# Feed-forward chunks of two consecutive tiles across layer ends, 15 in place of 18, in a six-layer local-attention kernel

**Profiler page.** How to read it: one execution, slowest core, us unless ns; L and a number is a source line. 1 busy time by engine, 2 the same in 40 slices (tenths; PEclk the granted TensorE clock), 3 DMA queues, 4 the chain that set the end, 5 groups by cost and what they waited for, 6 DMA issues and landing times. The chain is left out here.

```text
span 712.7 us, 19638 instructions; the slowest of 8 cores (700.4 to 712.7 us)
## 1 busy us (share of the span) xinstructions
PE 631.9 (89%) x6948; PEld 525.9 (74%) x6948; DVE 618.7 (87%) x2538; ACT 577.0 (81%) x1761; POOL 535.3 (75%) x593
## 2 busy tenths in 40 slices
PE   5568999999999999889989889989889989899984
PEld 5346788888777778677878777878677878778863
DVE  3687999888999988899988999998999998989845
ACT  1336788888988979888979888989888989999981
POOL 1457898688779878779878779878779877779621
PEclk9756888888999999999999999999999999999995
DMA  6520200100121100111100111100110000000000
GB/s 179 155 56 2 53 24 1 46 1 2 34 45 33 46 2 2 34 32 46 46 2 2 35 31 47 41 7 3 35 31 3 1 3 1 3 1 2 3 1 19
DMA packets 31446, 19.82 MB, mean 28 GB/s; under 512 B 10358, under 2 KB 30452, under 8 KB 31348
## 3 DMA queue, kind: packets, MB, share of 16 engines
q1 hardware_dynamic: 31348, 18.56, 9.6%
HBM read 18.23 MB, written 0.33 MB: 26 GB/s over the span
## 5 line engine op out<-in xcount | busy, mean ns | idle before, releaser
L947 PE MATMUL bank<-wqkv_hi,xw 128*128 128x512 f32 x720 | 228.0, 359 | 48.9 <-DVE rot_memory L651 43.3
L876 ACT ACTIVATE probs<-scores,nbias,rnorm 128x96 f32<-128x96 f32 x480 | 218.2, 464 | 4.4 <-DVE nbias L603 4.0
L734 POOL TENSOR_TENSOR rnorm<-sumsq,half_neg 128x8 f32<-128x8 f32 x120 | 202.0, 1684 | 0.0
L947 PEld LDWEIGHTS bank<-wqkv_hi,xw 128*128 128x128 f32 x720 | 123.6, 179 | 82.2 <-issue 38.3
L712 POOL TENSOR_TENSOR probs<-probs,rsum 128x384 f32<-128x384 f32 x120 | 100.2, 835 | 97.3 <-DVE rsum L566 96.8
L827 ACT ACTIVATE square<-bank 128x512 f32<-128x512 f32 x120 | 71.5, 596 | 72.2 <-PE bank L947 71.6
L947 PE MATMUL bank<-wqkv_lo,xw 128*128 128x512 f32 x360 | 118.8, 330 | 0.0
L725 POOL TENSOR_TENSOR rot_memory<-rot_memory 128x256 f32<-128x256 f32 x120 | 91.1, 759 | 11.7 <-DVE rot_memory L651 11.7
L561 DVE TENSOR_REDUCE sumsq<-square 128x8 f32<-128x512 f32 x120 | 81.9, 683 | 16.2 <-ACT square L827 14.5
L876 ACT ACTIVATION_READ_ACCUMULATOR probs<-scores,nbias,rnorm 128x1 f32 x480 | 94.4, 197 | 0.0
L583 DVE CUSTOM_DVE_ANT_0 scores<-bank,masks 128x96 f32<-128x96 f32 x480 | 91.3, 244 | 0.7 <-PE bank L1062 0.7
(11 more groups left out here) (107 smaller groups left out, 1232.7 us busy)
## 6 DMA issues: line engine op xcount, KB each, us to landing
wqkv<-in_Wqkv SPq DMA_DIRECT2D x24, 384.0 KB, 4.1
wo<-in_Wo SPq DMA_DIRECT2D x6, 512.0 KB, 4.0
w<-in_W SPq DMA_DIRECT2D x6, 341.0 KB
w<-in_W SPq DMA_DIRECT2D x6, 128.0 KB
rotary_sb<-in_rotary SPq DMA_DIRECT2D x1, 640.0 KB, 5.8
resid<-in_x SPq DMA_DIRECT2D x2, 256.0 KB, 4.6
fcols<-in_b SPq DMA_DIRECT2D x30, 0.5 KB
out_x<-xn SPq DMA_DIRECT2D x2, 128.0 KB, 2.0
```

Source lines behind the costliest of these rows:

```text
L734: pool.tensor_tensor(rnorm[:, u % NORM_RING, :], sumsq[:, r, 1, :], half_neg[:, 0:2 * QH], ALU.pow).then_inc(rnorm_done, 1)
L876: last = act.activation(probs[:, u % PROB_RING, h, :], scores[:, u % SCORE_RING, h, :], ACT.Exp, bias=nbias[:, u % SCORE_RING, h:h + 1], s ...
L947: last = pe.matmul(dst, xw[:, g % 2, part, window], w[:, l % 2, j, columns].rearrange("p a n -> p (a n)"), start=(i == 0), stop=(i == 2))
```

**Old kernel.**

| | value |
|---|---|
| timed, median of 3 | 710.05 us (709.84 to 711.04) |
| profiled execution, slowest core (core 2), span | 712.7 us |
| spans of the 8 cores in it | 700.4 to 712.7 us |
| its own device time | none on record beside the span |
| PE busy | 631.9 us (89%) |
| VectorE (DVE) busy | 618.7 us (87%) |
| ScalarE (ACT) busy | 577.0 us (81%) |
| GpSimd (POOL) busy | 535.3 us (75%) |
| table loads on ACT | x17 at the gelu line and x16 at the exponentials, 1283 ns each |
| mean granted TensorE clock, core 2 | 0.923 |

**Task.**

```python
x = x + layernorm(linear_attention(layernorm(x)))      # once, before the layers
y = layernorm(x)
for i in range(6):                                      # DEPTH
    y = attn_layer(shift_tokens(y), ...) + y            # 16 heads of 64, windows of 32 tokens
    y = ffn_layer(shift_tokens(y), ...) + y             # layer norm, W1 (128 -> 2*341), gelu gate, W2
x = x + layernorm(y)

def ffn_layer(x, g, bln, W1, b1, W2, b2):
    xn = (x - mean) / sqrt(var + 1e-5) * g + bln
    a, gate = split(xn @ W1 + b1)
    return a * gelu(gate) @ W2 + b2
```

**Change tried.** The feed-forward runs in 15 chunks of exactly two consecutive tiles, counted through all layers, so chunks 2, 7 and 12 take the last tile of one layer and the first of the next. `chunk_pieces` gives a chunk's parts by layer: each operation that reads a layer's weights or vectors (scale, up, gelu, gating, down, residual) is issued once per part. Chunks start every 8 slots. The last chunk has two tiles and uses the same banks as the others. The output is stored in pieces of 1, 2 and 2 tiles instead of 2, 2 and 1. The multiplication of the seam column of Y moves from POOL to DVE; the slots of weight casts, splits, tables and windows get one list for even and one for odd layers.

```diff
-WINDOW_SLOTS = (3, 2, 3, 2, 2)
+WINDOW_SLOTS = (2, 3)
...
-CHUNKS = [range(0, 2), range(2, 4), range(4, 5)]
-NCH = len(CHUNKS)
+FTT = 2
+FT = FTT * P
+CHUNKS = DEPTH * TILES // FTT
+RESULTS = [range(0, 1), range(1, 3), range(3, 5)]
+def chunk_pieces(f):
+    pieces = []
+    for i in range(FTT):
+        l, t = divmod(FTT * f + i, TILES)
+        if pieces and pieces[-1][0] == l:
+            pieces[-1][3] += P
+        else:
+            pieces.append([l, t * P, i * P, P])
+    return pieces
...
 def chunk_slot(f):
-    l, c = divmod(f, NCH)
-    return l * UL + (CHUNKS[c][-1] + 1) * QUADS - 1 + (Y_LAG if f == DEPTH * NCH - 1 else YW_LAG)
+    return (FTT * f + FTT) * QUADS - 1 + (Y_LAG if f == CHUNKS - 1 else YW_LAG)
...
-    ("straighten", (4, 7, 11)), ("transpose", (5, 8, 11)), ("stats", (7, 8, 12)), ("sum", (8, 8, 12)))}
+    ("straighten", (2, 5, 11)), ("transpose", (3, 6, 11)), ("stats", (4, 7, 12)), ("sum", (5, 7, 12)))}
...
-        ROUND_SLOTS = (1, 2, 5, 6, 9, 9, 12, 13, 14, 14, 17, 17)
-        SPLIT_SLOTS = (6, 6, 6, 6, 10, 10, 14, 15, 18, 18, 18, 18)
-        W1_SLOTS = (2, 6)
-        TABLE_SLOTS = (10, 12, 13, 14, 17)
+        ROUND_SLOTS = ((1, 2, 2, 2, 9, 10, 10, 10, 17, 18, 18, 18), (5, 6, 6, 6, 6, 6, 13, 14, 14, 14, 14, 14))
+        SPLIT_SLOTS = ((2, 2, 2, 2, 10, 10, 10, 10, 18, 18, 18, 18), (6, 6, 6, 6, 6, 7, 14, 14, 14, 14, 14, 15))
+        W1_SLOTS = ((2, 10), (5, 6))
+        TABLE_SLOTS = ((9, 10, 10, 17, 18), (13, 13, 14, 14, 15))
...
@@ residual
-                for side in range(2):
+                for l, c, a, n in chunk_pieces(f):
+                    for side in range(2):
...
@@ write_y
+                if g % TILES == 0:
+                    dve.wait_ge(y_written, g + 1)
+                    column = Y[:, SEAM:SEAM + 1]
+                    dve.tensor_tensor(column, column, seam[:], ALU.mult).then_inc(y_seam, 1)
...
@@ gpsimd
-                if (u := unit(n, YW_LAG)) is not None and u % UL == QUADS - 1:
-                    pool.wait_ge(y_written, u // QUADS + 1)
-                    column = Y[:, SEAM:SEAM + 1]
-                    pool.tensor_tensor(column, column, seam[:], ALU.mult).then_inc(y_seam, 1)
...
@@ gelu
-                act.activation(gate[0:cn, k, 0:w], src, ACT.Gelu,
-                               bias=fcols[0:cn, l % 2, 3 + CH + k:4 + CH + k]).then_inc(gelu_done, 1)
+                for l, _, a, w in chunk_pieces(f):
+                    last = act.activation(gate[0:cn, k, a:a + w], src[:, a:a + w], ACT.Gelu,
+                                          bias=fcols[0:cn, l % 2, 3 + CH + k:4 + CH + k])
+                last.then_inc(gelu_done, 1)
...
@@ up
                 def part(dst, c, cn):
-                    for i, (w, side) in enumerate(((w1_hi, fxn_hi), (w1_lo, fxn_hi), (w1_hi, fxn_lo))):
-                        last = pe.matmul(dst[0:cn], w[:, l % 2, c:c + cn], side[:, 0:n], start=(i == 0), stop=(i == 2))
+                    for l, _, a, n in chunk_pieces(f):
+                        for i, (w, side) in enumerate(((w1_hi, fxn_hi), (w1_lo, fxn_hi), (w1_hi, fxn_lo))):
+                            last = pe.matmul(dst[0:cn, a:a + n], w[:, l % 2, c:c + cn], side[:, a:a + n],
+                                             start=(i == 0), stop=(i == 2))
```

More of the change, by code:

```diff
@@ L57, with chunk_of, last_layer, chunks_through @@
 V_RING, ROT_RING, NORM_RING, Q_RING, SCORE_RING, PROB_RING, PT_RING, O_RING = 7, 3, 5, 2, 2, 3, 2, 2
-CHUNKS = [range(0, 2), range(2, 4), range(4, 5)]
-NCH = len(CHUNKS)
-FT = max(len(c) for c in CHUNKS) * P
-FTT = FT // P
+FTT = 2
+FT = FTT * P
+CHUNKS = DEPTH * TILES // FTT
+assert CHUNKS * FTT == DEPTH * TILES
+RESULTS = [range(0, 1), range(1, 3), range(3, 5)]
+def chunk_of(g):
+    return g // FTT
+def chunk_pieces(f):
[7 more added lines that the diff above has]
+    return pieces
+def last_layer(f):
+    return chunk_pieces(f)[-1][0]
+def chunks_through(l):
+    return chunk_of(l * TILES + TILES - 1) + 1 if l >= 0 else 0
 def chunk_slot(f):
-    l, c = divmod(f, NCH)
-    return l * UL + (CHUNKS[c][-1] + 1) * QUADS - 1 + (Y_LAG if f == DEPTH * NCH - 1 else YW_LAG)
-CHUNK_AT = {chunk_slot(f): f for f in range(DEPTH * NCH)}
+    return (FTT * f + FTT) * QUADS - 1 + (Y_LAG if f == CHUNKS - 1 else YW_LAG)
+CHUNK_AT = {chunk_slot(f): f for f in range(CHUNKS)}
 RESULT_SLOTS = {stage: [UNITS + n for n in slots] for stage, slots in (
-    ("straighten", (4, 7, 11)), ("transpose", (5, 8, 11)), ("stats", (7, 8, 12)), ("sum", (8, 8, 12)))}
+    ("straighten", (2, 5, 11)), ("transpose", (3, 6, 11)), ("stats", (4, 7, 12)), ("sum", (5, 7, 12)))}
 SLOTS = RESULT_SLOTS["sum"][-1] + 1
-def chunk_of_tile(t):
-    return next(c for c, tiles in enumerate(CHUNKS) if t in tiles)
 def kernel_program(nc, x, wkv_t, bkv, wq_t, bq, gn_w, gn_b, wo_t, bo,
@@ L219, in kernel_program @@
         PIECES = QUADS * 3
-        ROUND_SLOTS = (1, 2, 5, 6, 9, 9, 12, 13, 14, 14, 17, 17)
-        SPLIT_SLOTS = (6, 6, 6, 6, 10, 10, 14, 15, 18, 18, 18, 18)
-        W1_SLOTS = (2, 6)
-        TABLE_SLOTS = (10, 12, 13, 14, 17)
+        ROUND_SLOTS = ((1, 2, 2, 2, 9, 10, 10, 10, 17, 18, 18, 18), (5, 6, 6, 6, 6, 6, 13, 14, 14, 14, 14, 14))
+        SPLIT_SLOTS = ((2, 2, 2, 2, 10, 10, 10, 10, 18, 18, 18, 18), (6, 6, 6, 6, 6, 7, 14, 14, 14, 14, 14, 15))
+        W1_SLOTS = ((2, 10), (5, 6))
+        TABLE_SLOTS = ((9, 10, 10, 17, 18), (13, 13, 14, 14, 15))
         SCALAR_O = (0, 1, 2)
         def pieces(n, slots):
-            return [divmod(i, 3) for i, slot in enumerate(slots) if slot == n % UL]
+            return [divmod(i, 3) for i, slot in enumerate(slots[n // UL % 2]) if slot == n % UL]
         def wait(eng, semaphore, count):
@@ L259, in result @@
             return next((c for c, slot in enumerate(RESULT_SLOTS[stage]) if slot == n), None)
-        def f_ps(f):
-            return F_PS if f < DEPTH * NCH - 1 else S_PS
         def squares_first(n):
             return chunk(n, 4) is not None
-        def chunk_columns(f):
-            tiles = CHUNKS[f % NCH]
-            return tiles[0] * P, len(tiles)
         LN_CALLS = {"x": 0, ("out", 0): 2, ("x1", 0): 3, ("out", 1): 4, ("x1", 1): 5} | {
-            ("final", c): 6 + c for c in range(NCH)}
+            ("final", c): 6 + c for c in range(len(RESULTS))}
         WHOLE = [range(0, 4), range(4, ALL_TILES)]
@@ L322, in _ @@
                 wait(sp, w1_split, l)
-                wait(sp, x_ready, (l - 1) * NCH)
+                wait(sp, x_ready, chunks_through(l - 2))
                 for dst, src in (
@@ L336, in _ @@
                                      col(b1[l, side * HID + c0:side * HID + c0 + cn])).then_inc(ffn_in, 16)
-            for c, tiles in enumerate(CHUNKS):
+            for c, tiles in enumerate(RESULTS):
                 sp.wait_ge(z_out, c + 1)
@@ L384, in round_w1 @@
                 dve.wait_ge(ffn_in, (l + 1) * NFFN * 16)
-                wait(dve, up_done, (l - 1) * NCH * CH)
+                wait(dve, up_done, chunks_through(l - 2) * CH)
                 dve.tensor_copy(w1_hi[:, l % 2], w1[:]).then_inc(w1_high, 1)
@@ L482, in stats @@
             def stats(f):
-                _, tiles = chunk_columns(f)
                 dve.wait_ge(ft_done, f + 1)
-                for i in range(tiles):
-                    last = dve.bn_stats(fstat[:, i, :], f_ps(f)[0][:, i * P:(i + 1) * P])
+                for i in range(FTT):
+                    last = dve.bn_stats(fstat[:, i, :], F_PS[0][:, i * P:(i + 1) * P])
                 last.then_inc(fstat_done, 1)
                 dve.wait_ge(fstat_done, f + 1)
-                for i in range(tiles):
+                for i in range(FTT):
                     last = dve.bn_aggr(fmv[:, i, :], fstat[:, i, :])
@@ L492, in stats @@
                 dve.wait_ge(faggr_done, f + 1)
-                dve.tensor_scalar(fvar[:, 0:tiles], fmv[:, 0:tiles, 1], EPS, None, ALU.add).then_inc(eps_done, 1)
+                dve.tensor_scalar(fvar[:], fmv[:, :, 1], EPS, None, ALU.add).then_inc(eps_done, 1)
             def normalize(f):
-                _, tiles = chunk_columns(f)
                 dve.wait_ge(frs_done, f + 1)
-                for i in range(tiles):
-                    last = dve.tensor_scalar(fnorm[:, i, :], f_ps(f)[0][:, i * P:(i + 1) * P],
+                for i in range(FTT):
+                    last = dve.tensor_scalar(fnorm[:, i, :], F_PS[0][:, i * P:(i + 1) * P],
                                              fmv[:, i, 0:1], frs[:, i:i + 1], ALU.subtract, ALU.mult)
@@ L503, in gated @@
             def gated(f, k):
-                l, (c0, cn), n = f // NCH, HCH[k], chunk_columns(f)[1] * P
+                c0, cn = HCH[k]
                 dve.wait_ge(gelu_done, f * CH + k + 1)
                 dve.wait_ge(up_done, f * CH + (2 if k < 2 else CH))
[L508 to L511, removed]
+                value = F_PS[1][0:cn, k * FT:(k + 1) * FT] if k < 2 else F_PS[0][0:cn, FT:2 * FT]
@@ L513, in residual @@
+                for l, _, a, n in chunk_pieces(f):
```

(67 more changed lines are left out.)

42 lines of the change are left out of this document (17 added, 25 removed).

**After the run.** Slower: a run takes 2.3% more time than it did.

| | before | after |
|---|---|---|
| timed, median | 710.05 us (709.84 to 711.04) | 727.22 us (724.13 to 728.31) |
| ratio | | 1.0231, 95% interval 1.0205 to 1.0257 |
| profiled execution: slowest core's span | 712.7 us | 726.4 us (device time 728.2 us) |
| spans of the 8 cores | 700.4 to 712.7 | 714.8 to 726.4 |
| start of slot 20, median core | 139.3 | 141.0 |

The change made the kernel 17 us slower. In some executions of any of these kernels the cores of one die run at a lower clock than the others and the time is longer; ratios and ranges leave such executions out. Low-clock time is worked out from the granted clock of each slot: 2 x (1 - PEclk) x the slot's length, since the lower of the two levels (1.2 GHz) is half of the upper (2.4 GHz). Between median cores 1.8 us were lost before slot 20, 6.8 in slots 20 to 118 and 5.2 in the end, 13.8 in all.

A forecast was written before the change was run, and what follows sets the result against it. It held that no engine had much to spare in the layers, with PE, VectorE and ScalarE limiting in turn. Layers about 2 us shorter and the end 3 us shorter gave 710 - 2 - 3 = 705 us, range 697 to 714.

The forecast's parts named there:

- the other side: Layers, slower case: straddling pieces and packed casts delay the next projection 3 us in most odd-layer chunk periods; 714 us; slower 0.24.
- 15 x 43.1 = 646 us against 6 x 108.6 = 651 us: Layers: 120 slots at 43.1 us per 8 slots, against six old stretches of 108.6 us; 5 us less.
- A slot with a residual takes 7.17 us ... three such slots go away: Layers: three residual slots, VectorE busy 6.94 of 7.17 us, go away with two table loads each; supports the 5 us less.
- Regular slots for casts should give 1 or 2 us back: Layers: placing the casts in regular slots gains 1 or 2 us.
- 1 to 2 us each, 4 us together: Three chunks across layer ends: 21 more matmuls and narrower gelu, gating and residual operations cost 4 us together.
- the seam column on VectorE: Layers: the seam column's work on VectorE adds under 1 us.
- That is 3 us more: End: one chunk removes a wait of about 4 us, less 1 us for two-tile widths and output; 3 us gained.

**Why the prediction was wrong.**

The prediction was 705 us, faster, within 697 to 714; the measured time was 727.2, slower by 17 us. For the other side it had named one way, at 714 us: pieces of the straddling chunks and casts packed into the gelu slots would hold up the next projection by 3 us. It had the place right and the price wrong. The longest such wait did grow, from 1.9 to 3.7 us, but over slots 20 to 118 these waits came to about the same total (33.7 to 37.0 us on the cores before, 36.1 to 40.3 after). What they did to TensorE's clock was in no term.

**The cause of the measured outcome.** Three things. The first, TensorE's lower clock behind longer idle stretches, is the main one:

- The new rhythm gives TensorE one long idle stretch per chunk, and its clock is often granted low behind it. Low-clock time, the time at the lower of the two levels, rose in slots 20 to 118 (99 of the 120 slots of the layers) from 7.9 to 29.2 us on the median core. TensorE's idle time there did not grow (40.2 to 44.3 us before, 39.3 to 42.8 after); its busy time did, from 477 to 486 us on the median core. The slot behind a residual took 4.40 us where it kept the full clock and 6.03 in the 71 of 104 cases where it did not, an estimated 14 us a core, against about 3 us that low clock cost before. With 8 unused matmuls put into the idle stretch of each chunk, low-clock time went to zero on six of eight cores and the kernel, on the same chip, from 729.8 to 721.4 us, net of what the matmuls themselves cost. The Trainium skill, TensorE: Matmul & The Clock Gate, section HAM oscillation, tells of a kernel throttled again in every tile because TensorE waits for a transfer once per tile. The traces here agree in kind, with a wait for VectorE once per chunk: a granted clock of 0.72 and 0.79 in two of the residual slots, and 1.00 there with the matmuls added, though in 33 of 104 cases the clock held without them.
- The chunks that straddle a layer end pay for their pieces. Issued in one piece, which leaves out the earlier layer's weights, they took 1.4 to 1.5 us less each in the trace, 4.3 in all; that kernel was timed at 720.5 us, 6.7 less, but not beside the changed one.
- The part from slot 119 to the end grew from 44.7 to 49.9 us. With the chunk before last begun four slots later it took 46.5 us.

With all three edits the kernel took 713.3 us, ratio 1.0023 (0.9992 to 1.0053) to the one before, the cost of the added matmuls included.

**"15 x 43.1 = 646 us against 6 x 108.6 = 651 us".** The prediction took the length of one stretch of eight slots in the old kernel for every eight slots of the new one. This step set the sign for the layers, and it is the one that failed: it let the new rhythm keep the old one's clock. Both stretches were read on core 2, in a layer with some low clock (0.96 and 0.97). On core 5 of the same execution they are, with the whole layer of 20 slots last:

```profile
317.49:359.06 41.57, 37.91 (x452) 31.58 (x451) 39.00 (x164) 36.64 (x115) 35.54 (x41) 1.00 0.07 21
...
252.95:359.06 106.11, 96.06 (x1148) 80.52 (x1142) 98.97 (x409) 94.40 (x292) 88.01 (x98) 1.00 0.10 27
```

At the full clock the same sum is 15 x 41.6 = 624 us against 6 x 106.1 = 637 us: 13 us less, still further from the outcome. So a cleaner reading alone would not have saved it. In the new kernel eight slots, from one residual slot to the next, took 41.2 us on average where the clock held throughout, near the 41.6 of the full-clock reading, but that was so in 30 of 88 cases; in the other 58 they took 43.0. Slots 20 to 118 came to 527.7 us on the median core, 42.6 per 8. That 43.1 lies near 42.6 is luck: it is a reading with low clock in one stretch of an old layer, where the new kernel has it behind most chunks. With 42.6 and 106.1 the sum is 639 us against 637. In the old kernel the slots 20 to 118 took 520.9 us, 42.1 per 8.

**"A slot with a residual takes 7.17 us ... three such slots go away".** Three went, but only four table loads with them and not six: the last two chunks of the old kernel had shared theirs. The engines' busy times fell (VectorE by 9.8 us, ScalarE by 7.5), but the time didn't follow.

**"Regular slots for casts should give 1 or 2 us back".** Not borne out. With the old kernel's casts packed in the same way and nothing else changed, its longest waits for the rotation went from 1.9 to 3.4 us, its low-clock time in slots 20 to 118 rose from 7.9 to 23.4 us on the median core, these slots from 520.9 to 525.5 us, and it took 715.3 and 724.8 us where the old kernel beside it took 708 to 716. Even at the full clock the pair of gelu and residual slot took 13.8 us on some cores and 15.4 on others, in place of 14.5. Nor could the old list have been kept: with it the changed kernel took 736.5 us, since its casts then fall into residual slots of the odd layers.

**"1 to 2 us each, 4 us together" for the straddling chunks.** Right: 1.4 to 1.5 us each by the trace, 4.3 in all. What the seam column on VectorE costs was not measured alone.

**"That is 3 us more" at the end.** The prediction let the last chunk gain about 4 us, since it no longer waits for the other chunk's residual. Wrong in sign: 5.2 us were lost. That wait did go, but from the last Y tile to the last chunk's scaling only 1.0 us was won (4.9 to 3.9 us). The last Y tile came 1.3 us later, for the other chunk's gelu and two table loads stood among the last exponentials. From the scaling to the end took 4.9 us more: two tiles in place of one, VectorE busy with an output piece when the low part was due, and a TensorE more often at the lower clock (mean over the end 0.79, before 0.83). How the 4.9 us divide among these is not shown.

**What to carry to other kernels.**

Read the granted clock beside every stretch that a sum rests on, on the least disturbed core too, and ask whether the new order of work leaves it as it was, before one stretch is multiplied up. In a tightly coupled pipeline the sum of busy times is not the price of a change: ask where the waits of TensorE will lie, since here some 40 us of idle time cost more once it was cut into fewer and longer pieces. When fewer and larger pieces take the place of small ones, look at the ends apart: what overlapped there may now stand in the way.

**What the runs showed of the hardware.**

- Added work made the kernel faster: 13 groups of 8 matmuls that nobody uses, 729.8 to 721.4 us.
- TensorE was idle for the same time before and after the change (40 to 44 us and 39 to 43 us in slots 20 to 118), in pieces of at most 1.9 us and of up to 3.7 us. The lower clock followed 12 of 92 and 65 of 96 of those over 1.5 us.
- The cores of one execution, with the same program, differ by what clock they are granted: 517.1 to 537.5 us for the same 99 slots of the kernel with packed casts, at 13.7 and 40.9 us of low clock. With the full clock in both, the same pair of slots still took 13.8 us on three of them and 15.4 on two others.
- A table load on ScalarE took 1.28 us, and the next activation began 1.30 us after its start. The Trainium skill, ScalarE: Activation LUTs, section What ACT_TABLE_LOAD costs, has 1283 ns for the load, and the traces agree. It adds a drain of about 1380 ns to each switch. In the traces no such time shows: the load started at 692.10, 0.01 us after the activation before it had ended, and the next activation at 693.40.
